# Four image pieces, a gate ahead of the first weights, and fillers of TensorE in a new split

## The chip, the cores and the metric

The kernel runs on the eight cores of one Trainium2 chip, each on one image of the batch; the cores exchange nothing. The metric is the device time of one execution in microseconds (us), which is that of the slowest core. Every core has TensorE (PE in the profile, its weight loads PEld), VectorE (DVE), ScalarE (ACT), GpSimd (POOL) and SyncE (SP), and its own transfer (DMA) engines.

## The reference

An image of 256 channels by 1024 pixels goes through four attention layers. What the change touches is the head of the first one:

```
h   = group_norm(x)                 # 32 groups of 8 channels, over all pixels
q,k,v = Wq h + bq, Wk h + bk, Wv h + bv
out = x + Wp softmax(q^T k / 16) v + bp
```

The second layer is of the same kind. The third attends without a group norm over 32-wide queries and keys, and the fourth has eight heads of 32. All of it is in float32, with products formed from a high and a low part where exactness asks for it.

## The kernel before

The order of every engine's work is written out by hand; semaphores join the engines. The image lies in SBUF as `xa`: 128 partitions, two tiles `t` of channels, 1024 pixels each, which the code also calls two chunks `ch` of 512 pixels. Before the first layer's matmuls can run, two chains must be done:

1. *Statistics.* SP loads the image (L389 to L390) in two transfers of 512 KB, one for a tile. DVE waits for a tile (L1303) and takes the statistics of each of its chunks (L1152), then joins them (L1158). PE averages over groups (`group_mean`, L492 to L497), ACT squares the deviations (L892), PE adds the variance (`group_variance`, L499 to L501), DVE adds epsilon (L1162), POOL takes the power (L1082), DVE makes scale and shift (L1166 to L1168).
2. *Folded weights.* SP issues the query and key weights of layer 0 (L392, two transfers of 256 KB in rows of 1 KB) and the value and output weights (L393, 512 KB) right behind the image. PE multiplies query by key weights (`make_u_weights`, L440 to L449, which waits for the weights of L392 and for a column that POOL puts beside them), and ACT copies out the high part of each of the two results (L882).

ACT works in the order L892, L882 twice, L897. L897 writes the normalised image `h_hi`, so it comes after both copies of L882 whichever chain is done first. The first matmul of layer 0 is L531 and needs `h_hi`; from there on PE is busy nearly without a break.

PE's own order at the start is L660 to L668: 35 filler matmuls (`keep_busy`, L658), the wait for the constants (identity and group matrix, 128 KB, issued by ACT at L877), `group_mean(0)`, 3 fillers, `group_variance(0)`, `make_u_weights(0)`, a small bias, and layer 0. A filler multiplies a constant into a bank whose content nobody reads.

SP goes on at L394 and L395: it waits for the image and for L392's weights, and only then issues the weights of the other layers (L396 to L401). DVE takes no other work between the statistics and the join.

Of the kernel before, what the change touches and what calls it, by code (L numbers as in the profile page):

```python
# [28 lines left out]
CT = C // P  # L29
# [3 lines left out]
NCH = N // CH  # L33
# [10 lines left out]
DMA = 16  # L44
# [43 lines left out]
def build(nc, x, consts, small_dram, w_gn, w2, w3, out):  # L88
    ctx = ExitStack()
    with ctx:  # L90
        def sb(name, shape, dt=F32):
            return ctx.enter_context(nc.sbuf_tensor(name, shape, dt))

        def sem(name):
            return ctx.enter_context(nc.semaphore(name))

        def sems(name, n):
            return [sem(f"{name}{i}") for i in range(n)]
# [6 lines left out]
        xa = sb("xa", [P, CT, N])  # L105
# [71 lines left out]
        filler = turned[:, NCH - 1, 1, NT - 1, :]  # L177

        filler_set = sem("filler_set")
        consts_loaded, small_loaded, x_loaded = sem("consts_loaded"), sem("small_loaded"), sems("x_loaded", CT)  # L180
        wqk_loaded, wvp_loaded, w2_loaded, w3_loaded, out_w_loaded = sems("wqk_loaded", 2), sems("wvp_loaded", 2), sem("w2_loaded"), sem("w3_loaded"), sem("out_w_loaded")
        ones_set, set_for_pool, bq_wide_set = sem("ones_set"), sem("set_for_pool"), sem("bq_wide_set")
        uw_made, vw_made, u_bias_made = (sems(n, 2) for n in ("uw_made", "vw_made", "u_bias_made"))
# [30 lines left out]
        def tile(t):  # L214
            return slice(t * P, (t + 1) * P)

        def chunk(ch):
            return slice(ch * CH, (ch + 1) * CH)
# [20 lines left out]
        UW_BANKS, VW_BANK = (5, 3), 4  # L239
        BIAS_BANK, BIAS, T_BIAS = 6, 8, 10  # L240
        DMEAN_BANK, GMEAN_BANK, GVAR_BANK = 1, 2, 7
        FILLER_BANK, FILLERS = 3, (35, 3)
        O_BIAS_BANK = 7
        LAST_BANK = 4

# [26 lines left out]
        def qk_before(n):  # L272

            return sum(kind != "v" for kind, _, _ in UNITS[:n])
# [59 lines left out]
        def rows_copied(n):  # L334
            return (ring3_free, ring("rows", n, 0)[0] + 1) if n else (rows_done, 1)
# [8 lines left out]
        def sums_at(s):  # L344

            return [g for g, (at, _) in enumerate(SUMS) if at == s]

        def sums_through(n):

            return sum(k < (n + 1) * NT // 2 for _, k in SUMS)  # L350
# [20 lines left out]
        def stack(eng, n, of_group, done):  # L371

            kind, g, chunks = STACKS[n]
            part = "qk".index(kind)
            lo_row, at = (2, 1)[part], slice(chunks[0] * CH, (chunks[-1] + 1) * CH)
            eng.wait_ge(unit_lo, qk_before(unit_index(kind, g, chunks[-1]) + 1))
            for hd in of_group:
                for r in range(3):
                    src = qk3[g][part][r == lo_row][D * hd:D * (hd + 1), at]
                    dst = stacks[g][part][D * r:D * (r + 1), chunks[0]:chunks[-1] + 1, hd, :]  # L380
                    src = src.rearrange("p (c n) -> p c n", n=CH)
                    eng.dma_start(dst.bitcast(F32), src.bitcast(F32)).then_inc(done, DMA)
# [4 lines left out]
        @block.sync  # L387
        def _(sp):
            for t in range(CT):  # L389
                sp.dma_start(xa[:, t, :], x[:, t, :]).then_inc(x_loaded[t], DMA)  # L390
            for a in range(2):
                sp.dma_start(raw_qk[0][:, a, :, 0:C], w_gn[0][:, a]).then_inc(wqk_loaded[0], DMA)  # L392
            sp.dma_start(raw_vp[0], w_gn[0][:, 2:4]).then_inc(wvp_loaded[0], DMA)  # L393
            sp.wait_ge(x_loaded[CT - 1], DMA)  # L394
            sp.wait_ge(wqk_loaded[0], 2 * DMA)  # L395
            for a in range(2):  # L396
                sp.dma_start(raw_qk[1][:, a, :, 0:C], w_gn[1][:, a]).then_inc(wqk_loaded[1], DMA)
            sp.dma_start(raw_vp[1], w_gn[1][:, 2:4]).then_inc(wvp_loaded[1], DMA)
            sp.dma_start(raw2, w2).then_inc(w2_loaded, DMA)
            sp.dma_start(raw3, w3[:, 0:3]).then_inc(w3_loaded, DMA)  # L400
            sp.dma_start(out_w[:, :, :], w3[:, 3]).then_inc(out_w_loaded, DMA)  # L401

            def place_rows(n):

                sp.wait_ge(*rows_copied(n))
                dst = stacks[n // NCH][0][ST:ST + 1, n % NCH, :, :].rearrange("p h (t q) -> p (h t) q", q=P)
                sp.dma_start(dst.bitcast(F32), max_rows[n % 2].bitcast(F32)).then_inc(rows_placed[n], DMA)

            for n in range(POOL_STACK):
                stack(sp, n, range(HG), stacked[n])  # L410
            place_rows(0)
            stack(sp, POOL_STACK, range(POOL_HEADS, HG), stacked[POOL_STACK])
            for n in range(POOL_STACK + 1, len(STACKS)):
                stack(sp, n, range(HG), stacked[n])
            for n in range(1, BLK):
                place_rows(n)
            for ch in range(NCH):
                for t in range(CT):
                    sp.wait_ge(out_done, CT * ch + t + 1)
                    sp.dma_start(out[:, t, chunk(ch)], xa[:, t, chunk(ch)]).then_inc(stored, DMA)  # L420
            sp.wait_ge(stored, DMA * NCH * CT)
# [3 lines left out]
        def _(pe):  # L425
# [14 lines left out]
            def make_u_weights(l):  # L440

                pe.wait_ge(wqk_loaded[l], 2 * DMA)
                pe.wait_ge(bk_placed, l + 1)
                if l:
                    pe.wait_ge(exp_done[l - 1], NT)
                for t in range(CT):
                    for m in range(CT):
                        ins = mm(banks[:, UW_BANKS[t], 0:VW], wq[l][:, m, tile(t)], wk[l][:, m, :], start=m == 0, stop=m == CT - 1)  # L448
                    ins.then_inc(uw_made[l], 1)  # L449
# [49 lines left out]
            def group_variance(l):  # L499
                pe.wait_ge(gvar_in, l + 1)  # L500
                mm(banks[:, GVAR_BANK, 0:CT], gmean, vv[:, :], start=False, stop=True).then_inc(gvar_made, 1)  # L501
# [153 lines left out]
            def keep_busy(count):  # L655

                for _ in range(count):
                    mm(banks[:, FILLER_BANK, :], filler[:, 0:P], filler, start=True, stop=True)  # L658
# [4 lines left out]
            group_mean(0)  # L663
            keep_busy(FILLERS[1])
            group_variance(0)
            make_u_weights(0)
            pe.wait_ge(small_loaded, DMA)
            make_u_bias(0)  # L668
# [465 lines left out]
        def _(dve):  # L1134
# [15 lines left out]
            def statistics(ch, tiles=range(CT)):  # L1150
                for t in tiles:
                    nc.vector.bn_stats(stats[:, t, ch, :], xa[:, t, chunk(ch)]).then_inc(stats_made, 1)  # L1152
# [147 lines left out]
                finish(l, 0, 1)  # L1300

            for t in range(CT):
                dve.wait_ge(x_loaded[t], DMA)  # L1303
                for ch in range(NCH):
                    statistics(ch, [t])
            dve.wait_ge(small_loaded, DMA)
            normalise(0)
# [192 lines left out]
```

## Time and profile before

| | us |
|---|---|
| median of 3 runs | 350.81 |
| the 3 runs | 350.31, 350.81, 353.17 |
| the profiled execution: its own time | 352.33 |
| its span on the slowest core, core 7 | 350.4 |
| spans of the other seven cores | 346.5 to 347.4 |
| PE busy on core 7 | 338.4, 97% of the span |
| core 7: PE idle before L495 | 2.37 |

The profile counts the span of a core from its first to its last instruction; the time of the execution is 1.9 us more than the longest span. PE is busy 97% of the span, so what moves the end is mostly when PE starts its real work and whether it is held up after. Times of single instructions below are counted from the start of the core's own span.

### The profile page before, as it was taken

To read this page: it belongs to the slowest core of one execution; us is meant where nothing else is said; L and a number is where in the kernel's file an instruction comes from. 1 tells how busy PE (TensorE), PEld (TensorE's weight loads), DVE (VectorE), ACT (ScalarE), POOL (GpSimd) and SP (SyncE) were. 2 spreads that over 40 slices of the span, in tenths; PEclk is the share of its full clock that TensorE was granted. 3 is DMA by queue.
4 is the path that set the end of the run, shared out by engine and by line. 5 is a ranking of instruction groups with operands and counts; after the bars stand their busy time and mean duration, and the time that the engine had idled before them with its cause. 6 is when DMAs were issued, how large, how long until landed. Compare 5 with 4: busy or idle time off the path is not lost.

```text
span 350.4 us, 4787 instructions; the slowest of 8 cores (346.5 to 350.4 us)
## 1 busy us (share of the span) xinstructions
PE 338.4 (97%) x1854; PEld 237.8 (68%) x1854; DVE 237.8 (68%) x363; ACT 168.0 (48%) x309; POOL 136.2 (39%) x90
## 2 busy tenths in 40 slices
PE   8799999999999999999799999999999999999995
PEld 6578888789888887887699866754445445433331
DVE  2384769753867697526795477768777876747883
ACT  1062465420633655404784324386456556679830
POOL 0210556500005555000795442485556677560030
PEclk9899999999999999999989999999999999999999
DMA  6660000000000000000000024648300000000002
GB/s 139 181 230 0 1 2 0 3 0 0 2 0 2 0 1 3 0 0 2 0 0 2 3 60 105 150 107 208 95 1 0 2 1 2 0 2 2 0 32 90
DMA packets 7239, 12.49 MB, mean 36 GB/s; under 512 B 1616, under 2 KB 2832, under 8 KB 7216
## 3 DMA queue, kind: packets, MB, share of 16 engines
q1 hardware_dynamic: 6736, 11.64, 12.8%
q0 software_dynamic: 192, 0.39, 0.5%
q8 instruction: 15, 0.25, 0.3%
q10 hardware_dynamic: 288, 0.15, 0.2%
q14 instruction: 8, 0.07, 0.1%
HBM read 4.80 MB, written 1.05 MB: 17 GB/s over the span
## 4 chain that ended last, share of the span: by engine, by line
PE 83%; DVE 10%; DMA 3%; ACT 2%; issue 1%; SPq 0%; DVEq 0%; ACTq 0%
PE banks L431 33%; PE banks L772 10%; PE banks L783 9%; PE banks L745 6%; PE banks L584 5%; PE banks L790 3%; DMA xa<-in_x 3%; DVE full_max L1242 2%; PE banks L816 2%; DVE row_max L1240 2%; DVE half_max L1344 2%; PE banks L706 2%; PE banks L448 1%; DVE turned L1248 1%; PE banks L515 1%; PE banks L456 1%
## 5 line engine op out<-in xcount | busy, mean ns | idle before, releaser
L1344 DVE TENSOR_REDUCE half_max<-banks 128x1 f32<-128x512 f32 x96 | 59.4, 681 | 20.0 <-PE banks L745 20.0
L431 PE MATMUL banks<-turned,v_hi 128*128 128x512 f32 (+1 forms) x240 | 63.4, 353 | 0.0
L772 PE MATMUL banks<-turned 97*128 97x512 f32 x128 | 48.5, 422 | 0.3 <-ACT h L1029 0.3
L1077 POOL TENSOR_TENSOR probs<-probs,rden 128x1024 f32<-128x1024 f32 x24 | 45.4, 1894 | 1.9
L1075 POOL TENSOR_TENSOR rden<-den,neg_one 128x1 f32<-128x1 f32 x24 | 13.0, 540 | 84.4 <-ACT probs L924 84.2
L431 PEld LDWEIGHTS banks<-turned,v_hi 128*128 128x128 f32 x240 | 41.2, 189 | 5.9 <-issue 0.7
L772 PEld LDWEIGHTS banks<-turned 97*128 97x128 f32 x128 | 23.2, 188 | 28.2 <-issue 13.0
L431 PE MATMUL banks<-turned,v_lo 128*128 128x512 f32 (+1 forms) x120 | 41.7, 347 | 0.0
L924 ACT ACTIVATE probs<-banks,bias 128x1024 f32<-128x1024 f32 x24 | 26.8, 1119 | 28.0 <-DVE bias L1243 25.1
L745 PE MATMUL banks<-turned 96*128 96x512 f32 x96 | 39.6, 418 | 0.5 <-DVE half_max L1344 0.3
L1248 DVE TENSOR_TENSOR turned<-banks,turned 128x512 fp32r<-128x512 f32 x48 | 30.9, 684 | 13.3 <-ACT turned L930 13.3
L930 ACT ACTIVATE turned<-banks 128x512 fp32r<-128x512 f32 x48 | 26.3, 596 | 23.2 <-PE banks L584 23.1
L584 PE MATMUL banks<-ident_mean,probs 128*128 128x128 f32 x192 | 26.6, 284 | 1.0 <-DVE turned L1248 1.0
L584 PEld LDWEIGHTS banks<-ident_mean,probs 128*128 128x128 f32 x192 | 22.9, 146 | 5.1 <-issue 2.8
L431 PE MATMUL banks<-h_hi,u_hi 128*128 128x512 f32 x64 | 25.9, 404 | 0.0
L745 PEld LDWEIGHTS banks<-turned 96*128 96x128 f32 x96 | 18.1, 189 | 10.6 <-DVE half_max L1344 8.0
L431 PE MATMUL banks<-h_hi,u_lo 128*128 128x512 f32 x64 | 25.1, 392 | 0.0
L431 PE MATMUL banks<-h_lo,u_hi 128*128 128x512 f32 x64 | 25.0, 390 | 0.0
L431 PEld LDWEIGHTS banks<-turned,v_lo 128*128 128x128 f32 x120 | 22.7, 189 | 2.9
L1240 DVE TENSOR_REDUCE row_max<-banks 128x1 f32<-128x1024 f32 x16 | 19.6, 1222 | 7.1 <-PE banks L431 6.9
L1256 DVE SCALAR_TENSOR_TENSOR xa<-banks,o_b,xa 128x512 f32<-128x512 f32 (+1 forms) x13 | 9.2, 709 | 20.8 <-PE banks L431 20.8
L1357 DVE TENSOR_REDUCE half_max<-banks 128x2 f32<-128x1024 f32 x16 | 18.5, 1218 | 5.3 <-PE banks L722 5.2
(186 smaller groups left out, 636.7 us busy)
## 6 DMA issues: line engine op xcount, KB each, us to landing
turned<-u_lo SPq DMA_DIRECT2D x24, 64.0 KB, 2.0
turned<-v_lo SPq DMA_DIRECT2D x12, 128.0 KB, 2.3
turned<-v_hi SPq DMA_DIRECT2D x12, 128.0 KB, 2.3
turned<-u_hi SPq DMA_DIRECT2D x18, 64.0 KB, 2.0
xa<-in_x SPq DMA_DIRECT2D x2, 512.0 KB, 8.2
raw<-in_w SPq DMA_DIRECT2D x4, 256.0 KB, 7.4
raw<-in_w SPq DMA_DIRECT2D x2, 512.0 KB, 8.5
out<-xa SPq DMA_DIRECT2D x4, 256.0 KB, 2.6
```

Source lines behind the costliest of these rows:

```text
L431: ins = mm(dst, lhs[i], rhs[j], start=first and n == 0, stop=last and n == 2)
L584: ins = nc.tensor.transpose(turn_bank(half)[:, j, :], probs[:, it % PB, tile(half * TCH + j)], ident)
L745: mm(max_bank(c), stacks[g][0][0:ST, ch, hd, tile(t)], stacks[g][1][0:ST, half, hd, :], start=True, stop=True).then_inc(max3_made, 1)
L772: mm(dst, stacks[g][1][0:ST + 1, jt // TCH, hd, tile(jt % TCH)], stacks[g][0][0:ST + 1, ch, hd, :], start=True, stop=True).then_inc(ring3_ ...
L783: ins = mm(banks[D * hd:D * (hd + 1), PV_BANK, :], v3[:, jt, (n // NCH * HG + hd) * D:(n // NCH * HG + hd + 1) * D], probs3[s % PB3][:, hd ...
L924: run(probs[:, it % PB, :], pair(2 * (it % 2)), ACT.Exp, bias=bias[:, it:it + 1], scale=SCALE_C if l < 2 else 1.0, accum_out=den[:, it:it ...
L930: run(turned_half(0, it, half), turn_bank(half), ACT.Copy).then_inc(turned_hi[l], 1)
L1077: tt(probs[:, it % PB, :], probs[:, it % PB, :], rden[:, it:it + 1].to_broadcast([P, N]), ALU.mult).then_inc(p_done[l], 1)
L1240: link(nc.vector.tensor_reduce(row_max[:, at], pair(2 * (it % 2)), AX_X, ALU.max))
L1248: tt(turned_half(1, it, half), turn_bank(half), turned_half(0, it, half).bitcast(F32), ALU.subtract).then_inc(turned_lo[l], 1)
L1344: nc.vector.tensor_reduce(half_max[:, n % 2, m // NCH, m % NCH:m % NCH + 1], max_bank(c), AX_X, ALU.max).then_inc(max3_done, 1)
L1357: nc.vector.tensor_reduce(of_heads[:, at:at + 2, t], banks[:, first:first + 2, :], AX_X, ALU.max).then_inc(first_done, 1)
```

## The change

The image comes in four transfers of 256 KB, each a tile and a chunk (rows of 2 KB instead of 4 KB), each with its own semaphore. DVE waits for each of the four before it takes its statistics. SP waits for all four before it issues the weights of layer 0; the waits behind them stay. PE issues 28 fillers instead of 35 ahead of `group_mean(0)`, still 3 after it, and 6 new ones between `group_variance(0)` and `make_u_weights(0)`.

```
-        consts_loaded, small_loaded, x_loaded = sem("consts_loaded"), sem("small_loaded"), sems("x_loaded", CT)
+        consts_loaded, small_loaded, x_loaded = sem("consts_loaded"), sem("small_loaded"), sems("x_loaded", CT * NCH)
-        FILLER_BANK, FILLERS = 3, (35, 3)
+        FILLER_BANK, FILLERS = 3, (28, 3, 6)
 # SP
             for t in range(CT):
-                sp.dma_start(xa[:, t, :], x[:, t, :]).then_inc(x_loaded[t], DMA)
+                for ch in range(NCH):
+                    sp.dma_start(xa[:, t, chunk(ch)], x[:, t, chunk(ch)]).then_inc(x_loaded[NCH * t + ch], DMA)
+            for part in range(CT * NCH):
+                sp.wait_ge(x_loaded[part], DMA)
             for a in range(2):
                 sp.dma_start(raw_qk[0][:, a, :, 0:C], w_gn[0][:, a]).then_inc(wqk_loaded[0], DMA)
             sp.dma_start(raw_vp[0], w_gn[0][:, 2:4]).then_inc(wvp_loaded[0], DMA)
-            sp.wait_ge(x_loaded[CT - 1], DMA)
             sp.wait_ge(wqk_loaded[0], 2 * DMA)
 # PE
             keep_busy(FILLERS[1])
             group_variance(0)
+            keep_busy(FILLERS[2])
             make_u_weights(0)
 # DVE
             for t in range(CT):
-                dve.wait_ge(x_loaded[t], DMA)
                 for ch in range(NCH):
+                    dve.wait_ge(x_loaded[NCH * t + ch], DMA)
                     statistics(ch, [t])
```

## Rows read from the trace of the kernel before

**Rows 1.** The page: span, and the chain that ended last, by engine.

```profile
span 350.4 us, 4787 instructions; the slowest of 8 cores (346.5 to 350.4 us)
...
PE 83%; DVE 10%; DMA 3%; ACT 2%; issue 1%; SPq 0%; DVEq 0%; ACTq 0%
```

**Rows 2.** Cores: span and mean granted clock of two of them.

```profile
core 4: 346.6 us, clock 1.000
...
core 7: 350.4 us, clock 0.989
```

**Rows 3.** Timeline of core 7: start, duration, engine, line; idle before in brackets.

```profile
11.75 1.29 DVE L1152 BATCH_NORM_STATS2 stats<-xa 128x6 f32<-128x512 f32 x2 [3.77 <-DMA xa<-in_x]
...
13.52 0.35 PE L495 MATMUL banks<-mv,dev_mean 128*128 128x2 f32 x2 [2.37 <-DVE mv L1158]
...
15.34 3.41 PE L448 MATMUL banks<-raw 128*128 128x258 f32 x8
...
20.02 1.40 PE L531 MATMUL banks<-h_hi,u_w_hi 128*128 128x512 f32 x4 [0.48 <-ACT h_hi L897]
```

**Rows 4.** Core 7, one stretch; the last three columns: granted clock, DMA share, GB/s.

```profile
15.00:15.50 0.50, 0.50 (x4) 0.44 (x3) 0.00 (x0) 0.00 (x0) 0.00 (x0) 0.50 0.89 211
```

**Rows 5.** Timeline of core 4, from the image's issue to the first layer.

```profile
0.74 0.86 SPq L390 DMA_DIRECT2D xa<-in_x  x2
...
7.75 1.29 DVE L1152 BATCH_NORM_STATS2 stats<-xa 128x6 f32<-128x512 f32 x2 [0.18 <-DMA xa<-in_x]
...
10.61 0.88 SPq L397 DMA_DIRECT2D raw<-in_w  x2
...
11.92 0.28 PE L495 MATMUL banks<-mv,dev_mean 128*128 128x2 f32 x2
...
13.43 1.99 PE L448 MATMUL banks<-raw 128*128 128x258 f32 x8
...
16.69 1.40 PE L531 MATMUL banks<-h_hi,u_w_hi 128*128 128x512 f32 x4 [0.48 <-ACT h_hi L897]
```

**Rows 6.** PE timelines: cores 5, 3, 1. Last: L658's durations, ns min/median/max.

```profile
8.73 3.33 PE L658 MATMUL banks<-turned 128*128 128x512 f32 x14
...
12.18 0.35 PE L495 MATMUL banks<-mv,dev_mean 128*128 128x2 f32 x2 [0.91 <-DVE mv L1158]
...
13.90 1.99 PE L448 MATMUL banks<-raw 128*128 128x258 f32 x8
...
L658 PE MATMUL banks<-turned x38: 387/389/796, 1.5 to 14.7; 128*128 128x512 f32 x38
```

**Rows 7.** The stretch from 0 to 8 us of cores 0 and 1, in this order.

```profile
0.00:8.00 8.00, 6.54 (x18) 5.17 (x19) 0.55 (x5) 1.28 (x1) 0.20 (x4) 1.00 0.63 130
...
0.00:8.00 8.00, 6.55 (x16) 5.18 (x17) 0.55 (x5) 1.28 (x1) 0.20 (x4) 1.00 0.68 169
```

**Rows 8.** Core 4: stretches of the image, of the weights, and behind L397's issue.

```profile
4.00:6.50 2.50, 2.50 (x7) 1.93 (x7) 0.22 (x1) 0.00 (x0) 0.01 (x1) 1.00 0.93 314
6.50:10.50 4.00, 4.00 (x19) 3.32 (x18) 2.63 (x6) 0.00 (x0) 1.90 (x5) 1.00 0.82 240
10.50:11.50 1.00, 1.00 (x6) 0.81 (x6) 0.00 (x0) 0.00 (x0) 0.00 (x0) 1.00 0.23 94
```

**Rows 9.** L397, cores 1, 3 and 5: us from each issue to landing.

```profile
DMA to landing us min/median/max: 3.3/3.6/3.9
...
DMA to landing us min/median/max: 5.4/6.0/6.5
...
DMA to landing us min/median/max: 5.3/5.5/5.7
```

**Rows 10.** The page's DMA issues: KB each, median us from issue to landing.

```profile
raw<-in_w SPq DMA_DIRECT2D x2, 512.0 KB, 8.5
```

**Rows 11.** Timelines: core 4's user of L393's weights; core 7's first work of POOL in layer 0.

```profile
19.80 1.89 PE L456 MATMUL banks<-raw 128*128 128x256 f32 x8
...
37.35 0.54 POOL L1075 TENSOR_TENSOR rden<-den,neg_one 128x1 f32<-128x1 f32 x1 [14.55 <-ACT probs L924]
```

More of the change, by code:

```diff
@@ L179, in build @@
         filler_set = sem("filler_set")
-        consts_loaded, small_loaded, x_loaded = sem("consts_loaded"), sem("small_loaded"), sems("x_loaded", CT)
+        consts_loaded, small_loaded, x_loaded = sem("consts_loaded"), sem("small_loaded"), sems("x_loaded", CT * NCH)
         wqk_loaded, wvp_loaded, w2_loaded, w3_loaded, out_w_loaded = sems("wqk_loaded", 2), sems("wvp_loaded", 2), sem("w2_loaded"), sem("w3_loaded"), sem("out_w_loaded")
@@ L241, in build @@
         DMEAN_BANK, GMEAN_BANK, GVAR_BANK = 1, 2, 7
-        FILLER_BANK, FILLERS = 3, (35, 3)
+        FILLER_BANK, FILLERS = 3, (28, 3, 6)
         O_BIAS_BANK = 7
@@ L389, in _ @@
             for t in range(CT):
-                sp.dma_start(xa[:, t, :], x[:, t, :]).then_inc(x_loaded[t], DMA)
+                for ch in range(NCH):
+                    sp.dma_start(xa[:, t, chunk(ch)], x[:, t, chunk(ch)]).then_inc(x_loaded[NCH * t + ch], DMA)
+            for part in range(CT * NCH):
+                sp.wait_ge(x_loaded[part], DMA)
             for a in range(2):
@@ L393, in _ @@
             sp.dma_start(raw_vp[0], w_gn[0][:, 2:4]).then_inc(wvp_loaded[0], DMA)
-            sp.wait_ge(x_loaded[CT - 1], DMA)
             sp.wait_ge(wqk_loaded[0], 2 * DMA)
@@ L665, in _ @@
             group_variance(0)
+            keep_busy(FILLERS[2])
             make_u_weights(0)
@@ L1302, in _ @@
             for t in range(CT):
-                dve.wait_ge(x_loaded[t], DMA)
                 for ch in range(NCH):
+                    dve.wait_ge(x_loaded[NCH * t + ch], DMA)
                     statistics(ch, [t])
```

## Prediction

> **What bounds the kernel now.** I began with the page's span and its chain of waits [rows 1]: PE carries 83% of the chain and only 3% hangs on transfers, so nothing at the head can be worth more than a few microseconds of 350. The view of the cores comes next [rows 2]: seven cores lie between 346.5 and 347.4 us and core 7 ends at 350.4. The metric is core 7, so the question is what it lost. Its timeline answers [rows 3]: the second half of its image is there only at 11.75 us, PE idles for 2.37 us before the group mean L495 at 13.52, the folded-weight matmul L448 starts at 15.34 and takes 3.41 us, and L531, where layer 0 starts, comes at 20.02. In between the granted clock was 0.50, which is 1.2 GHz instead of 2.4 [rows 4]. Core 4 is the undisturbed case [rows 5]: image there at 7.75, group mean at 11.92, L448 at 13.43 for 1.99 us, L531 at 16.69. From L531 to the end core 4 takes 346.6 - 16.69 = 329.9 us and core 7 350.4 - 20.02 = 330.4. So 3.3 of core 7's 3.8 us are lost ahead of L531, and what a core loses there it keeps to the end, one for one.
>
> The reader should also see what sets L448. On core 4 the image had been there for four microseconds when L495 ran: PE was simply still in its 35 fillers. Core 3, with its image later, idled 0.91 us before L495 and kept its clock [rows 6]. L531 then follows L448 by 3.26 us on core 4 and by 4.68 us on core 7, whose clock was low. The statistics chain is not what L531 waits for: its ACT instruction stands behind both copies of the folded weights.
>
> **The change, part by part.** *Fillers.* Fourteen fillers at the high clock took 3.33 us on core 5, of which the last one's own 0.39 us is no spacing: (3.33 - 0.39)/13 = 0.226 us each [rows 6]. Seven fewer move L495 from 11.92 to 10.34. Six new ones give back 1.36 us of the 1.58, so PE is ready for L448 at 13.43 - 0.23 = 13.20 on core 4 and at 13.90 - 0.23 = 13.67 on core 1, the last of the undisturbed ones. If weights and statistics are there, this part is a gain of 0.23 us and no more: the head is shortened by one filler, because the six cover what the seven uncovered.
>
> *Image in four pieces.* SP has two more issues of 0.43 us [rows 5]: the last piece is issued at about 2.0 instead of 1.2. Earlier pieces keep the queues busy meanwhile, so I cost it at nothing. Alone in the queues with the constants, the image lands sooner on the late cores. A pair of cores needs 2 x (1.05 + 0.13 + 0.02) = 2.40 MB for image, constants and small vectors. Cores 0 and 1 together moved 8 x (130 + 169) = 2.39 MB in their first 8 us [rows 7]. So the bytes are in by 8.0; 7.9 is my value without a price for the shorter rows. That price has no row of its own. Core 4 drew the image in rows of 4 KB at 314 GB/s and weights in rows of 1 KB at 240 [rows 8]; were 2 KB as slow as 1 KB, 1.05 MB would take 4.4 us instead of 3.3. Its bounds are therefore 0 and 1.0 us, and a gain from it is excluded, since smaller rows saved nothing anywhere. I take 0.2 (the four pieces are nearer to the image's old rows, and the stretch at 240 includes its run-out): landed at 8.1.
>
> *Statistics piece by piece.* DVE's two per tile take 1.29 us, so 0.65 each [rows 5]. With the last piece at 8.1 they end at 8.8 and the join, a few tenths, at 9.1, ahead of L495 at 10.3 by 1.2 us. The finer waits buy nothing that PE waits for. Nothing else stands behind them on DVE.
>
> *The gate on SP.* This is where the risk lies. L392's weights were issued at 1.6; now they wait for the image, at 8.1 + 0.1 = 8.2. The nearest rows for their way are those of L397: the same two transfers of 256 KB, issued into an empty queue with more behind them. The second is issued 0.44 us after the first. Landed, counted from the first issue: 0.44 + 3.9 = 4.3 us on core 1, 0.44 + 5.7 = 6.1 on core 5, 0.44 + 6.5 = 6.9 on core 3 [rows 9]. Part of this is the empty pipe: in the microsecond around L397's issue core 4 moved only 94 GB/s [rows 8]. The weights are thus in between 8.2 + 4.3 = 12.5 and 9.1 + 6.9 = 16.0. The quick cores still meet 13.2; for the slowest of eight, the one that counts, I take core 5's way: 8.2 + 6.1 + 0.1 = 14.4 for L448. PE idles there for a microsecond, about what core 3 stood without losing its clock.
>
> The Trainium skill (DMA: Bandwidth & Descriptors, Measured) advises batches of 1 MiB or more; the pieces of 256 KB go against it. By its figures the gate would cost little, though (same page, Latency and other measured facts, with its fixed cost of about 2 us, and HBM Reference, Specifications (TRN2), with 358 GB/s per core): 0.52 MB need 1.5 us after that, 8.2 + 0.4 + 2 + 1.5 = 12.1, which would be in time. The transfers of rows 9, which share their queues, took longer, and the sum goes by them.
>
> *Behind the gate.* L393's weights are issued at about 9.1; with the 8.5 us that such a transfer took before [rows 10] they are in at 17.6, and their user L456 comes at 19.8 [rows 11]: 2.2 us of cover, more where L448 is late itself. The weights of later layers (L396 on) are issued at some 14.4 instead of 10.6 to 13.2. The first of them is needed by POOL before its first work of the layer at 37.35 [rows 11], so this costs nothing.
>
> *Sum.* Slowest core: L448 at 14.4, L531 at 17.66, 330.2 us more (between 329.9 and 330.4): span 347.9. The profiled time exceeds its span by 352.33 - 350.4 = 1.9, so 349.8 us. Against the profiled execution that is -2.5; against the median of 350.81, whose slowest core must have lost less than core 7 here, it is -1.0. The typical core does not gain: it goes from 13.4 to somewhere between 13.2 and 14.4.
>
> **The rivals.** *A, the weights are in time everywhere.* Then core 1 is the last, 13.67 + 3.26 + 330.2 = 347.1, and 349.0 us. For it: core 1's 4.3 us, which would land them at 12.5, and that only L393's 0.5 MB stands behind these weights, where L397's had some 2 MB behind them. By the Trainium skill's figures above this would be the case. Against: all eight cores would have to be within 5.0 us, and two of the three in rows 9 are over 6.
>
> *B, slower: the late weights cost the clock.* PE has nothing between its sixth new filler (13.2) and the weights. If they are late by more than core 3's 0.91 us and towards core 7's 2.37, the clock falls and L448 to L531 takes 4.68 us. With the weights at 14.9 (core 3's way, 8.2 + 6.9 less rounding): 14.9 + 4.68 + 330.4 = 350.0, so 351.9 us, 1.1 over the median. It decides at an idle time between 0.91 and 2.37 us. For it: every core now passes through one chain, image, gate, weights. Against: fillers and L495's group keep PE occupied until 13.2.
>
> *C, the image is late all the same.* Core 7 got it 4 us after core 4 with the same issues; if that came from sharing memory with a neighbour and not from the weights, a core has its image at 10.5, its weights at 16.7, and 16.7 + 3.26 + 330.2 = 350.2, so 352.1 us (353.5 with the low clock). The change then doesn't do what it says. Against it: half of the bytes that were in flight in that stretch are gone.
>
> **How the numbers follow.** The forecast has a chance of 0.42, A 0.27, B 0.18, C 0.09, anything else 0.04. The predicted time is the forecast's, 349.8. The forecast alone reaches from 349.3 to 350.6 (weights 0.5 earlier to 0.8 later). The range takes in A and nearly all of B: 348.7 (A with the best core 0.3 sooner) to 352.0. Changes within 1%, 3.5 us here, are about what a measurement of this kernel cannot tell from none. Faster by that (under 347.3) would need a span of 345.4, below every core of today; only an effect outside the head gives it: 0.02. Slower (over 354.3) needs C with a worse clock, or something unforeseen: 0.04. The rest, 0.94, is no change.
>
> **What would show it.** In the profile after: statistics' last wait ends near 8.1 on all cores (price of the pieces); L392 issued at about 8.2; L495 at 10.3 (fillers); the idle time of PE before L448, on the slowest core, about 1 us with the transfer as releaser (gate); L448 at 1.99 us and a clock of 1.00 from 13 to 18 (else B); L456 without a wait. The prediction is wrong if L448 starts at 13.2 on all cores, if it starts after 15, or if the spans of the cores still spread by 3 us.

## The result, and the profile after

The changed kernel takes 354.3 us (median of 7 runs, 353.94 to 355.0) beside 350.44 for the kernel before: ratio 1.0104, 95% interval 1.0080 to 1.0127. It is slower by about 1%, where 349.8 us was forecast. Executions in which the cores of a die ran in a slower state, which any of these kernels shows now and then, are left out of every time and ratio in this document.

The cores come first again, here four of eight (span, mean granted clock):

```profile
core 0: 349.6 us, clock 0.994
core 1: 352.3 us, clock 0.985
core 2: 351.1 us, clock 0.989
...
core 7: 350.2 us, clock 0.994
```

Against [rows 2]: before, one core had fallen behind; now all eight lie between 349.6 and 352.3, and all show a clock under 1 (on cores 0 and 7 that is not the head's doing: their granted clock is 1.00 up to 40 us and falls to 0.83 between 170 and 180, as on core 3 before). The execution took 354.22 us, again 1.9 more than its longest span. The timeline of core 1, the slowest, shows where (start, duration, engine, line, idle before):

```profile
8.50 1.32 DVE L1155 BATCH_NORM_STATS2 stats<-xa 128x6 f32<-128x512 f32 x2 [1.22 <-DMA xa<-in_x]
9.18 0.90 SPq L395 DMA_DIRECT2D raw<-in_w  x2
...
10.51 0.28 PE L497 MATMUL banks<-mv,dev_mean 128*128 128x2 f32 x2
...
12.02 1.63 PE L660 MATMUL banks<-turned 128*128 128x512 f32 x6
...
15.89 2.58 PE L450 MATMUL banks<-raw 128*128 128x258 f32 x8 [2.24 <-DMA raw<-in_w]
...
19.83 2.05 PE L533 MATMUL banks<-h_hi,u_w_hi 128*128 128x512 f32 x4
```

Set this beside [rows 5]. The image is in at about 9.1 and the group mean (L497) runs at 10.51, 1.4 us sooner than core 4's 11.92. The six new fillers end at 13.65. Then PE has nothing for 2.24 us, and its releaser is the transfer of the weights: SP issued them at 9.18, and the multiply of the folded weights (L450, before L448) starts at 15.89 instead of 13.43. On the slowest core before it was 15.34 [rows 3]. The gate had emptied core 1's queues: they moved nothing from 9 to 10 us and 29 GB/s from 10 to 11, with the weights issued at 9.18 (last column: GB/s):

```profile
9.00:10.00 1.00, 1.00 (x6) 0.84 (x5) 0.90 (x3) 0.00 (x0) 0.00 (x0) 1.00 0.00 0
10.00:11.00 1.00, 1.00 (x9) 0.88 (x8) 0.20 (x2) 0.17 (x1) 0.00 (x0) 1.00 0.12 29
```

Then the clock, in the stretch view of core 1 and of core 2 (the last three columns are granted clock, DMA share, GB/s):

```profile
17.00:22.00 5.00, 5.00 (x18) 4.30 (x17) 3.14 (x8) 3.59 (x6) 0.00 (x0) 0.52 0.88 169
```

```profile
16.00:17.00 1.00, 1.00 (x4) 0.78 (x3) 0.00 (x0) 0.00 (x0) 0.00 (x0) 0.50 0.31 115
17.00:18.00 1.00, 1.00 (x4) 0.81 (x3) 0.02 (x1) 0.38 (x1) 0.00 (x0) 0.50 0.74 151
```

This is 1.2 GHz, as on core 7 before [rows 4], but now on six of eight cores. On core 1 the low level lasts into layer 0, so that from L533 to the end it takes 352.3 - 19.83 = 332.5 us instead of 329.9 to 330.4. On core 2 it has passed by 19, and the rest takes 330.6. On core 3 the low level lasts past L533 too (331.4). Cores 0 and 7 waited longer than core 1 and kept their clock, as the 2.01 us of their multiplies show (core 0, then core 7):

```profile
15.54 2.01 PE L450 MATMUL banks<-raw 128*128 128x258 f32 x8 [2.85 <-DMA raw<-in_w]
```

```profile
16.45 2.01 PE L450 MATMUL banks<-raw 128*128 128x258 f32 x8 [2.90 <-DMA raw<-in_w]
```

### The profile page after: what moved, and what is told of

Read it like the earlier page. It is cut to its first block, busy times and chain, and to the rows that moved or that the text cites. A ratio compares the mean times of both kernels' runs of the same rounds, so it can differ in the third digit from the quotient of the medians.

```text
span 352.3 us, 4788 instructions; the slowest of 8 cores (349.6 to 352.3 us)
## 1 busy us (share of the span) xinstructions
PE 340.6 (97%) x1853; PEld 239.4 (68%) x1853; DVE 237.4 (67%) x363; ACT 168.2 (48%) x309; POOL 136.2 (39%) x90
## 3 DMA queue, kind: packets, MB, share of 16 engines
q1 hardware_dynamic: 7024, 11.64, 13.3%
## 4 chain that ended last, share of the span: by engine, by line
PE 82%; DVE 10%; DMA 4%; ACT 2%; issue 1%; SPq 0%; ACTq 0%; DVEq 0%
PE banks L433 33%; PE banks L775 10%; PE banks L786 9%; PE banks L748 6%; PE banks L586 5%; PE banks L793 3%; DVE full_max L1245 2%; PE banks L819 2%; DVE row_max L1243 2%; DMA xa<-in_x 2%; DVE half_max L1347 2%; PE banks L709 2%; DMA raw<-in_w 2%; DVE turned L1251 1%; PE banks L450 1%; PE banks L517 1%
## 5 line engine op out<-in xcount | busy, mean ns | idle before, releaser
L1251 DVE TENSOR_TENSOR turned<-banks,turned 128x512 fp32r<-128x512 f32 x48 | 30.9, 684 | 13.5 <-ACT turned L933 13.5
```

The lines of the kernel that those rows point to most:

```text
L1251: tt(turned_half(1, it, half), turn_bank(half), turned_half(0, it, half).bitcast(F32), ALU.subtract).then_inc(turned_lo[l], 1)
```

## The experiments

Every kernel ran with the kernel before beside it on the same chip; ratios are to that kernel. Line numbers shift by a few from kernel to kernel; the tile names stay. Of each, the head of all eight cores was read from the timelines of one profiled execution. "Issued" is SP's first issue of layer 0's weights, "landed" its next issue behind the wait for the query and key weights (mean over the cores, in us from a core's start; where nothing gates them the second wait on the image can be the later one), "multiply" the start of the folded-weight matmul. "Low clock" counts the cores whose clock fell at the head, in that one execution.

| kernel | issued | landed | multiply: mean, last | cores with a low clock | ratio (95%) |
|---|---|---|---|---|---|
| before | 1.6 | 11.8 | 13.8, 15.3 | 1 | 1 |
| changed | 8.8 | 15.6 | 15.6, 16.4 | 6 | 1.0104 (1.0080 to 1.0127) |
| changed, again | 8.6 | 15.2 | 15.2, 15.8 | 3 | 1.0108 (1.0014 to 1.0203) |
| pieces only | 2.7 | 12.4 | 13.7, 14.4 | 0 | 0.9988 (0.9949 to 1.0027) |
| gate only | 8.0 | 13.0 | 13.5, 14.1 | 1 | 1.0060 (1.0028 to 1.0091) |
| gate only, again | 7.9 | 13.3 | 13.6, 14.5 | 2 | 1.0043 (1.0012 to 1.0074) |
| fillers only | 1.6 | 12.1 | 15.6, 19.0 | 5 | 1.0084 (1.0056 to 1.0112) |
| gate and pieces | 8.4 | 14.5 | 14.6, 14.9 | 3 | 1.0121 (1.0059 to 1.0184) |
| gate and pieces, again | 8.3 | 14.4 | 14.5, 15.0 | 2 | 1.0085 (1.0054 to 1.0116) |
| pieces and fillers | 2.6 | 12.2 | 15.9, 17.6 | 6 | 1.0093 (1.0074 to 1.0113) |

### Each part by itself

The image in four pieces, nothing else:

```
-                sp.dma_start(xa[:, t, :], x[:, t, :]).then_inc(x_loaded[t], DMA)
+                for ch in range(NCH):
+                    sp.dma_start(xa[:, t, chunk(ch)], x[:, t, chunk(ch)]).then_inc(x_loaded[NCH * t + ch], DMA)
```

> The image in four pieces with their waits on DVE, and nothing else of the change: layer 0's weights are issued right behind the image, fillers stay 35 and 3. Theory 1 (the gate costs all of it: weights that start only with the image there land 2 to 3 us after PE has run out of fillers, and PE's clock falls): the multiply of the folded weights starts at 13.4 to 14 on most cores, and the time is that of before, 350.4, within 0.6. Theory 2 (rows of 2 KB and two more issues slow the image and what stands behind it): the image lands later than with two transfers and the time is 352 or more.

349.81 us beside 350.17, no difference that can be measured, as theory 1 had it; by itself the split neither gains nor costs.

The gate alone, before's kernel with this ahead of L392:

```
+            for t in range(CT):
+                sp.wait_ge(x_loaded[t], DMA)
             for a in range(2):
                 sp.dma_start(raw_qk[0][:, a, :, 0:C], w_gn[0][:, a]).then_inc(wqk_loaded[0], DMA)
```

> The gate alone: the image in two transfers of 512 KB as before, SP waits for both before it issues layer 0's weights, fillers stay 35 and 3. Theory 1: image at about 8, weights at about 15.3 to 16.4, PE idle from about 13.5 on, so an idle time of 2 to 3 us, the granted clock at half on several cores for the microseconds behind, and 353.5 to 354.5 us. Theory 2 (pieces or fillers are responsible): near 350.5.

352.24 us, ratio 1.006, and 1.0043 in the second pair of runs: about half of the loss, and less than expected, since the weights were in at 13.0 on the mean and not at 15.3. Core 4's came in time; core 0's did not, and its clock fell after 1.46 us of idle time (multiply of core 0, then of core 4):

```profile
14.07 3.20 PE L449 MATMUL banks<-raw 128*128 128x258 f32 x8 [1.46 <-DMA raw<-in_w]
```

```profile
12.76 1.99 PE L449 MATMUL banks<-raw 128*128 128x258 f32 x8
```

The fillers alone, 28, 3 and 6:

```
-        FILLER_BANK, FILLERS = 3, (35, 3)
+        FILLER_BANK, FILLERS = 3, (28, 3, 6)
...
             group_variance(0)
+            keep_busy(FILLERS[2])
```

> The fillers alone: 28, 3 and 6, the image in two transfers, no gate. Theory 1: cores whose image is in by 10 us lose nothing (multiply of the folded weights at 13.2); cores whose image comes at 11 to 12 idle 1.6 us longer ahead of the group mean, so the slowest core is a little slower if at all: 350.3 to 352. Theory 3 (the seven fillers moved out of the first block let the clock fall by themselves): half clock on most cores and 353 or more.

353.21 us, ratio 1.0084. This was the surprise: I had costed the part at a gain of 0.23 us. It is the size that theory 3 named, with five clocks down, but not quite its mechanism: each of the five had waited 1.06 us or more ahead of the group mean, and the three cores that waited 0.41 us or not at all kept their clock. The wait of theory 1 is there, and theory 1 priced it too low. Core 5, whose image came last, shows how one late piece of data is paid three times (PE timeline, then two stretches):

```profile
13.31 0.56 PE L495 MATMUL banks<-mv,dev_mean 128*128 128x2 f32 x2 [3.36 <-DVE mv L1159]
...
16.29 2.90 PE L658 MATMUL banks<-turned 128*128 128x512 f32 x6
19.00 1.94 PE L448 MATMUL banks<-raw 128*128 128x258 f32 x8
```

```profile
13.00:14.00 1.00, 0.69 (x4) 0.72 (x4) 0.21 (x2) 0.09 (x1) 0.37 (x1) 0.50 0.19 78
...
16.00:19.00 3.00, 3.00 (x10) 2.41 (x9) 1.63 (x6) 0.00 (x0) 0.72 (x1) 0.50 1.00 255
```

PE waits 3.36 us for the statistics with its 28 fillers spent; the clock falls while it waits; and the six fillers behind the variance, which were to keep PE warm, now run at 1.2 GHz for 2.90 us instead of 1.6, with the weights long there. L448 comes at 19.00. Core 7 of the same execution idled only 1.06 us ahead of the same matmul, and its clock fell too (PE timeline, then a stretch):

```profile
11.62 0.35 PE L495 MATMUL banks<-mv,dev_mean 128*128 128x2 f32 x2 [1.06 <-DVE mv L1159]
```

```profile
14.00:16.00 2.00, 2.00 (x6) 1.56 (x5) 1.51 (x5) 0.00 (x0) 0.33 (x1) 0.50 0.76 76
```

The Trainium skill (TensorE: Matmul & The Clock Gate, HAM oscillation) tells of a kernel whose clock fell in each wait for a transfer, and advises to put more matmuls ahead of each wait, so that PE stays warm. The trace agrees with the first of these, with a wait of 3.36 us and half the clock on core 5.

### Two parts together

The changed kernel without its gate (the waits on the image moved behind L396):

> The changed kernel without the gate: four pieces, fillers 28, 3 and 6, layer 0's weights issued right behind the image. Theory 1 as it now stands (any wait of more than about 1 us at the head lets the clock fall, be it for the weights or for the image): without the gate the image is in at 9 to 12 us as with the pieces alone, 28 fillers end at 10, PE idles 1 to 2.5 us ahead of the group mean on several cores, and the time is 352.5 to 353.8 as with the fillers alone. Theory 7 (the gate is the whole loss): 350.4.

353.24 us, and not theory 7's 350.4, so theory 1 in its wider form: without the gate the image is late for 28 fillers. PE of core 5 idles 2.15 us ahead of the group mean and multiplies at 17.63:

```profile
12.06 0.44 PE L497 MATMUL banks<-mv,dev_mean 128*128 128x2 f32 x2 [2.15 <-issue]
...
17.63 2.59 PE L450 MATMUL banks<-raw 128*128 128x258 f32 x8
```

The gate and the pieces, with the old fillers 35 and 3:

> Gate and pieces together, with the old fillers 35 and 3. Against the gate alone (352.75) it tells what the pieces add under the gate, against the changed kernel (354.3) what the fillers add. Theory 8 (rows of 2 KB slow the image by 0.4 to 0.8 us, and the weights start later by that): 353.2 to 354. Theory 9 (pieces cost nothing; gate alone plus moved fillers make the 354.3): 352.75 within 0.4.

354.49 us, with four runs from 352.2 to 355.5, above what either theory had; the weights were issued 0.4 us later than with the gate alone, as theory 8 had it, and then took another 1.1 us longer. A second look at the changed kernel on the same chip:

> The changed kernel once more, beside the three above on one chip, for its landing times: weights 6.4 to 7.2 us after their first issue if the first profile was typical, 5 to 6 if it was not. 354.3 us within 0.5.

353.96 us; weights in 6.6 us after their issue on the mean (5.4 to 7.0). So the first profile was typical but for the one quick core. Between gate and pieces with either set of fillers no difference is clear: the seven fillers cost little once the gate brings the image early.

### Is it the clock or the wait?

The changed kernel with `FILLERS = 3, (28, 3, 18)`, so that PE works until the weights are there and, as it turned out, 0.6 to 2.4 us beyond:

> The changed kernel with 18 fillers instead of 6 between the group variance and the multiply of the folded weights, which at 0.226 us each keep PE busy to about 15.5 to 16.4. Theory 1 (two losses: the weights' lateness of about 2 us and, on top of it, a clock that falls in the idle time and costs 1.5 us and more): no core's clock falls at the head, the multiply starts at 15.5 to 16.5 and takes 1.99 us, and the time is 351.5 to 352.2, some 2.3 under the changed kernel's 354.3. Theory 4 (all of it is the lateness of the weights; the clock costs nothing that matters): 354.3 as before the edit.

352.28 us, ratio 1.0061 (1.0043 to 1.0079). No core's clock fell at the head. PE of core 7:

```profile
12.27 4.35 PE L660 MATMUL banks<-turned 128*128 128x512 f32 x18
16.46 1.90 PE L450 MATMUL banks<-raw 128*128 128x258 f32 x8
```

The multiply comes no sooner than in the changed kernel (16.54 at the latest, on core 2, against 16.45 there), and yet 1.5 us (by the ratios) to 2.0 us (by the medians) are saved. These are the clock's. The changed kernel's own profile agrees: its latest multiply was core 7's, whose clock stayed up, and core 7 ended 2.1 us before core 1. The other 2 us or so of the loss go with the late multiply. In the changed kernel it is late because the weights are; here the weights were in at 14.1 to 15.7, and it is the long fillers that hold it back, so this run prices the clock and does not show what the weights' lateness alone costs. Theory 1 holds for the clock; its other half rests on that sum.

### Why the weights were so late

Under the gate the pieces cost something that they don't cost alone. To tell the rows' length from the number of transfers, the image came in four transfers of 256 KB with the old rows of 4 KB, each half of the partitions:

```
+                for part in range(2):
+                    rows = slice(part * P // 2, (part + 1) * P // 2)
+                    sp.dma_start(xa[rows, t, :], x[rows, t, :]).then_inc(x_loaded[t], DMA)
```

> The gate with fillers 35 and 3, and the image in four transfers of 256 KB that keep the old rows of 4 KB: each is half of the partitions of a tile instead of half of its pixels. Theory 8 (the rows of 2 KB slow the image): image and weights as with the gate alone, weights issued at 7.9 on the mean of the cores and landed 5.0 us later, 352.3 us. Theory 10 (the number of transfers does it): as with gate and pieces, issued at 8.4, landed 6.1 us later, 353.5 to 354.5.

354.23 us, ratio 1.0111 (1.0074 to 1.0149). On the same chip, the gate with two transfers and with the four pieces again:

> The gate alone (two transfers, fillers 35 and 3) once more, on the same chip as its neighbours: weights issued at 7.9 on the mean of the cores, landed 5.0 us later, 352.3 us if the first profile was typical.

> Gate and four pieces with fillers 35 and 3 once more, on the same chip as its neighbours: weights issued at 8.4 on the mean of the cores, landed 6.1 us later, 354.0 to 354.5 us; if pieces cost nothing under the gate, both numbers fall to those of the gate alone.

351.9 and 353.34 us. The weights were issued at 7.9, 8.3 and 9.2 us (two transfers, four pieces, four half tiles) and landed at 13.3, 14.4 and 14.8. The long rows did not bring the two transfers' times back, so the short rows are not needed for the loss. The time is theory 10's, its details are not: the half tiles were slowest in delivering the image, and their weights then took 5.5 us and not 6.1. Beside the rows and the count this run also differs in a third thing, the partitions of a transfer (64 and not 128), and in a fourth: SP is busy issuing the image for 0.86 us with two transfers, for 1.8 to 2.3 us with the four pieces and for 2.5 us with the half tiles (first of four pieces, then of half tiles):

```profile
0.74 1.81 SPq L391 DMA_DIRECT2D xa<-in_x  x4
```

```profile
0.74 2.50 SPq L392 DMA_DIRECT2D xa<-in_x  x4
```

The last part of the image is asked for later in the same order in which the image arrives later. The number of transfers with its issue time is therefore the likelier cause, but no run holds the issue time fixed, and none excludes that each of the two splits was slow for a reason of its own. The first pair of runs had shown the same for the two transfers against four pieces (8.0 and 13.0 against 8.4 and 14.5). Why the weights' own way is longer behind an image in pieces (6.1 us in both runs, against 5.0 and 5.4) stays open. The eight cores asking at more nearly the same moment does not explain it by itself: their issues lay as close together with two transfers (7.6 to 8.3, second run) as with four (7.9 to 8.7).

What stands behind the awaited weights was the next suspect. The changed kernel with the value weights issued only after the wait for the others:

```
-            sp.dma_start(raw_vp[0], w_gn[0][:, 2:4]).then_inc(wvp_loaded[0], DMA)
             sp.wait_ge(wqk_loaded[0], 2 * DMA)
+            sp.dma_start(raw_vp[0], w_gn[0][:, 2:4]).then_inc(wvp_loaded[0], DMA)
```

> The changed kernel, with the 512 KB of value and output weights issued only when the query and key weights have landed. Theory 5 (in the gate's shadow the 512 KB behind them share the transfer engines with the 512 KB that PE waits for): these land 1 to 2 us sooner, 5 us after their first issue instead of 6.4 to 7.2, the multiply starts at 13.5 to 14.5, the clock stays high on most cores, 351 to 352.5 us. Theory 6 (the way is latency and memory contention of eight cores that all ask in the same microsecond, whatever stands behind): they land as before, at 15.3 and later, and the time is 354.

352.52 us, ratio 1.0074 (1.0045 to 1.0103). Landed at 13.8 on the mean, 5.2 us after the issue; in the profile no core's clock fell at the head, but this was the fastest of the four executions that count (351.44 us), and in the slowest, 352.98 us, four cores have a mean clock of 0.984 to 0.989. On core 5 SP's wait ended 3.9 us after the issue, on core 7 it took 6.6:

```profile
8.21 0.90 SPq L395 DMA_DIRECT2D raw<-in_w  x2
12.08 0.34 SPq L397 DMA_DIRECT2D raw<-in_w  x1
```

```profile
8.92 0.90 SPq L395 DMA_DIRECT2D raw<-in_w  x2
15.48 0.34 SPq L397 DMA_DIRECT2D raw<-in_w  x1
15.51 2.01 PE L450 MATMUL banks<-raw 128*128 128x258 f32 x8 [1.76 <-DMA raw<-in_w]
```

The same on the gate with two transfers and 35 fillers:

> The gate with the image in two transfers, fillers 35 and 3, and the 512 KB of value weights issued only when the query and key weights are in. Theory 5 (what stands behind the awaited weights slows them by about 1.3 us): landed 4 us after their first issue, at 12 on the mean, so before PE's fillers end at 13.4 on nearly all cores, no clock falls, and the time is 350.0 to 350.8, that of before. If it stays at 352, the contention is between the cores and not with the value weights.

350.98 us beside 350.39, ratio 1.0026 (0.9998 to 1.0054), between what the two sides expected. In the profiled execution (352.2 us) one clock fell. The weights landed at 13.1, against 13.3 with the value weights right behind them. So theory 5 is right for the changed kernel (1.4 to 1.6 us of the 6.6 to 6.8) and hardly for this one (0.2), where it had expected 1.3. Even with only 512 KB on their way the slowest core waited 6.6 and 6.4 us in the two profiles.

### The gate's empty queue

Last, the query and key weights stay right behind the image, and only the value weights wait for it:

```
             for a in range(2):
                 sp.dma_start(raw_qk[0][:, a, :, 0:C], w_gn[0][:, a]).then_inc(wqk_loaded[0], DMA)
-            sp.dma_start(raw_vp[0], w_gn[0][:, 2:4]).then_inc(wvp_loaded[0], DMA)
             sp.wait_ge(x_loaded[CT - 1], DMA)
+            sp.dma_start(raw_vp[0], w_gn[0][:, 2:4]).then_inc(wvp_loaded[0], DMA)
```

> The kernel before, where SP issues the query and key weights right behind the image but the value weights only when the image is in. Theory 11 (an awaited transfer that is queued behind the image costs only its own bytes; the gate's loss is the empty queue and its latency): the image lands at 8 to 10, the query and key weights at 10 to 11.5, both ahead of PE's 35 fillers, no idle time, the multiply at 13.4 on nearly all cores, 349.3 to 350.0 us. Theory 6 (memory contention of the eight cores sets it, however it is queued): as before, 350.4.

349.84 us beside 350.28, ratio 0.9986 (0.9967 to 1.0005), a time that cannot tell theory 11 from theory 6; the arrivals can. Query and key weights were in by 10.8 us on the mean and 12.5 at the latest, no multiply waited for them, and no core's clock fell. The slowest image, core 4:

```profile
10.61 1.29 DVE L1152 BATCH_NORM_STATS2 stats<-xa 128x6 f32<-128x512 f32 x2 [2.59 <-DMA xa<-in_x]
12.38 0.35 PE L495 MATMUL banks<-mv,dev_mean 128*128 128x2 f32 x2 [0.98 <-DVE mv L1158]
...
13.97 1.99 PE L448 MATMUL banks<-raw 128*128 128x258 f32 x8
```

Compare core 7 before [rows 3], whose image came a microsecond later and cost 3.3. Theory 11 holds for the arrivals: queued behind the image the awaited 512 KB were in 1.6 us after it on the mean (9.2 and 10.8; an estimate by the 314 GB/s of [rows 8] gives 1.7 for their bytes), 2 us and more sooner than with any gate ahead of them. The same with the image in pieces:

> The same with the image in four pieces, fillers 35 and 3. If four transfers slow the image by 0.5 us here too, PE's fillers still cover it: 349.5 to 350.2. If pieces hurt only in company of the gate, equal to its neighbour with two transfers.

349.67 us, ratio 0.9983 (0.9967 to 0.9999), the lowest of all: at the edge of what can be told from no change. The image was in at 10.4 on the mean and not at 9.2, so the pieces delay it here too, and the 35 fillers cover it. And with pieces and the moved fillers:

> Pieces, gate on the value weights alone, and the moved fillers 28, 3 and 6. The image is in at 8.5 to 10, statistics end at 9.5 to 11, the 28 fillers at 10: an idle time of up to 1 us on the late cores, so some fall of the clock: 350.5 to 352.5. If the image is in by 9 on all cores, 349.3.

351.74 us, ratio 1.0046 (1.0026 to 1.0065). The 28 fillers lose against 35 once more (349.67): core 7 idled 1.35 us ahead of its group mean, its clock fell and it multiplied at 16.19. This pair differs in the fillers alone. Against the changed kernel, the same run differs only in where SP's wait for the image stands, behind the query and key weights instead of ahead of them: 1.0046 against 1.0104 and 1.0108, so 2 us of the loss go with that one move. Taking the wait away altogether (the kernel without its gate) gave only 1.0093: there the value weights are issued with the image still on its way, and the group mean comes at 11.5 us on the mean instead of 10.9.

## Why the prediction was wrong

- *What bounds the head.* Right: in the two profiles a core's lateness at L531 stays to the end, within a microsecond (329.8 to 330.8 us from there), except where the low clock outlasts L531 (331.4 us on core 3, 332.5 on core 1, 2.1 more than before).
- *Fillers: "a gain of 0.23 us and no more".* Wrong. It holds only where image and weights are in time. Alone the part costs 0.84% and beside the gate on the value weights 0.6% (1.0046 against 0.9983). Core 3's 0.91 us before L495 [rows 6], with 35 fillers, said that 28 would leave such a core 2.5 us idle; I read it as a sign that the clock stands a wait.
- *Image at 8.1.* Somewhat short: it was in between 8.3 and 9.2, later than core 4's 7.75 before and sooner than core 7's 11.75. The 0.2 for the split was short of the 0.4 to 0.5 that two pairs of runs show under the gate. My bound rested on the rows' length alone, and the two more issues I put at nothing; the run with long rows speaks for the transfers and their issue time, without proving it.
- *The gate: 6.1 us on the slowest core, L448 at 14.4.* This term failed first. The weights took 6.4 to 7.2 us on all cores, and the slowest multiply came at 16.45; on core 1, which ended last, at 15.89, 1.5 over the forecast. I took the middle one of rows 9 for the slowest of eight cores. The latest weights of my bounds, 16.0, were nearly the fact, but the range of the time did not follow them.
- *"PE idles there for a microsecond, about what core 3 stood without losing its clock."* This step failed next and cost the most: PE idled 2.1 to 2.9 us and six clocks fell. On core 1 the low clock made L450 to L533 3.94 us for the 3.26 of the sum, and the rest 332.5 for 330.2: 3.0 of the 4.4 us by which the profiled execution exceeds the forecast. Rival B was the mechanism: a wait of PE for the gated weights, and then L450 to L533 in 3.9 to 5.0 us. With 14.9 + 4.68 + 330.4 and 1.9 us it came to 351.9; core 1 gives 15.89 + 3.94 + 332.5 + 1.9 = 354.2. One microsecond of the 2.3 that it fell short is the weights, the rest the longer low clock, 2.1, less the 0.7 by which core 1 went from L450 to L533 sooner. (B's 14.9 was a slip: 8.2 + 6.9 is 15.1, so its own sum is 352.1, still short, and the top of the range, 352.0, lay below it.)
- *By the Trainium skill's figures the weights would be in at 12.1* (DMA: Bandwidth & Descriptors, Latency and other measured facts, with HBM Reference, Specifications (TRN2)). The trace disagrees, with 15.3 to 16.4, and so does it with rival A.
- *Rival C* did not happen: with the gate no core's image was late. That half of the change works, and it buys nothing, because the weights behind it now end last.
- *Behind the gate.* Right: L458 had its weights in time. POOL waited longer for layer 2's on core 1 (view of the waits: total, times, longest), but was through with them at 27.7, ahead of its first work of the layer at 38.84:

```profile
POOL raw L1088 <- DMA raw<-in_w: 13.5, 1, 13.5
```

Of the loss of 3.9 us, 1.5 to 2.0 are the clock's, by the run with 18 fillers, and the rest goes with the later multiply, which in this kernel waits for the weights.

## What to carry to other kernels

A wait in the issuing queue between two transfers does not only order them: it empties the queue, and the second starts on its way with its whole latency, here 4 to 7 us for 512 KB, with nothing to hide it but what was kept for it. To let one transfer go first, queue it first, and gate what nobody awaits soon. Keep-warm work belongs ahead of the wait that can be late, and its length is set by the slowest of the cores, not by the typical one; behind a wait that came late it ran at the low clock here (six fillers in 2.90 us) and delayed what was ready.

## What the runs showed of the hardware

- The clock fell after idle times of PE as short as 1.06 us (core 7, fillers only) and 1.46 us (core 0, gate only), and stayed high through 2.85 and 2.90 us (cores 0 and 7 of the changed kernel). No run here shows what decides within this band, so an idle time that one core stood proves nothing for eight.
- The same two transfers of 256 KB took 3.9 to 7.2 us from first issue to landing under a gate; on the cores of one execution (value weights later) it was 3.9 to 6.6.
- Two transfers split into four brought a later image and later weights when SP waited for them (weights issued at 7.9 and 8.3, landed at 13.3 and 14.4), and no measurable time when it did not, though the image came later there too (10.4 against 9.2 with the gate on the value weights).
